# Block sums in small steps and on GpSimd, a first super divided by samples, and 18 more unread passes of TensorE

**Trace summary.** One profiled execution on the slowest core, in us unless ns is written; L12 is line 12 of the kernel. 1 busy time (PEld: TensorE's weight loads), 2 busy tenths in 40 slices (PEclk: granted clock), 3 DMA queues, 4 the chain that ended last, 5 costly groups with the idle time before them and its releaser, 6 DMA issues.

```text
span 878.5 us, 14776 instructions
## 1 busy us (share of the span) xinstructions
PE 844.0 (96%) x3608; PEld 671.3 (76%) x3608; DVE 828.7 (94%) x2475; ACT 717.6 (82%) x2366; POOL 731.7 (83%) x646
## 2 busy tenths in 40 slices
PE   2698999999999999999999999999999999999997
PEld 2376888788788878878887878878787887888875
DVE  3388999999999999999999999999999999999975
ACT  3478888898888889888888988888898888888861
POOL 6487989888898989888998989899888989877741
PEclk9899999999999999999999999999999999999999
DMA  5890532608063260806235080623508071350000
GB/s 182 172 214 4 133 39 69 103 12 158 4 141 31 77 95 18 154 4 150 21 88 84 19 153 4 151 21 93 78 19 153 4 163 8 87 81 1 1 1 0
DMA packets 100568, 65.63 MB, mean 75 GB/s; under 512 B 75137, under 2 KB 86145, under 8 KB 96514
## 3 DMA queue, kind: packets, MB, share of 16 engines
q1 hardware_dynamic: 94274, 58.91, 34.9%
q0 software_dynamic: 4096, 2.11, 1.5%
q10 hardware_dynamic: 2112, 3.67, 1.2%
HBM read 59.40 MB, written 5.26 MB: 74 GB/s over the span
## 4 chain that ended last, share of the span: by engine, by line
PE 89%; DVE 3%; SPq 2%; DMA 2%; issue 1%; ACT 1%; POOL 1%; ACTq 0%; DVEq 0%
PE P L837 26%; PE P L840 25%; PE P L841 25%; PE acc L831 3%; PE acc L830 3%; PE acc L832 3%; DVE acc L707 1%; SPq L377 1%; POOL gathered L401 1%; PE acc L817 1%; PE x_ps L864 1%; PE acc L822 1%; ACT t L522 1%; DMA x_dram<-x_sorted 1%; DMA R<-x_dram 0%
## 5 line engine op out<-in xcount | busy, mean ns | idle before, releaser
L522 ACT ACTIVATE t<-P,xT 128x128 f32<-128x128 f32 x2048 | 582.5, 383 | 72.4 <-PE P L841 63.5
L411 POOL TENSOR_TENSOR t<-t 128x512 f32<-128x512 f32 x384 | 513.9, 1338 | 93.6 <-ACT t L522 80.6
L707 DVE SCALAR_TENSOR_TENSOR acc<-P,xT,acc 128x128 f32<-128x128 f32 x1792 | 492.6, 337 | 5.1 <-PE P L841 4.5
L837 PE MATMUL P<-w_hi,u_hi 128*128 128x512 f32 x1024 | 408.4, 399 | 9.2 <-ACT t L522 5.3
L840 PE MATMUL P<-w_lo,u_hi 128*128 128x512 f32 x1024 | 400.9, 391 | 0.0
L841 PE MATMUL P<-w_hi,u_lo 128*128 128x512 f32 x1024 | 400.0, 391 | 0.0
L837 PEld LDWEIGHTS P<-w_hi,u_hi 128*128 128x128 f32 x1024 | 192.2, 188 | 66.7 <-ACT t L522 12.4
L841 PEld LDWEIGHTS P<-w_hi,u_lo 128*128 128x128 f32 x1024 | 192.3, 188 | 42.4
L840 PEld LDWEIGHTS P<-w_lo,u_hi 128*128 128x128 f32 x1024 | 192.3, 188 | 38.8 <-issue 1.0
L401 POOL DMA_INDIRECT gathered<-tables,rows x128 | 123.7, 967 | 21.3 <-issue 7.0
L492 ACT ACTIVATE z_hi<-zb 128x512 fp32r<-128x512 f32 x120 | 72.2, 602 | 41.8 <-DVE zb L640 41.0
(11 more groups left out here) (97 smaller groups left out, 321.6 us busy)
## 6 DMA issues: line engine op xcount, KB each, us to landing
R<-x_dram SPq DMA_DIRECT2D x60, 512.0 KB, 8.6
X<-x_dram SPq DMA_DIRECT2D x136, 64.0 KB, 4.5
X<-x_dram SPq DMA_DIRECT2D x60, 128.0 KB, 2.5
w_raw<-w ACTq DMA_DIRECT2D x8, 256.0 KB, 6.0
gathered<-tables,rows POOLq DMA_INDIRECT x128, 2.4
x_dram<-x_sorted SPq DMA_DIRECT2D x32, 64.0 KB, 1.8
x_plain<-gathered SPq DMA_DIRECT2D x16, 128.0 KB, 1.7
xT<-x_plain SPq DMA_DIRECT2D x16, 128.0 KB, 11.3
```

Of the source, the lines that this page charges most:

```text
L411: pool.tensor_tensor(total, total, t[:, s, k, :], ALU.add).then_inc(pool_step, 1)
L522: op = act.activation(t[:, b % 2, i, N * j:N * j + N], P[:, a % A_BANKS, N * j:N * j + N], ACT.Copy, scale=x_of(S, e, q, 4 * i + j))
L707: dve.scalar_tensor_tensor(at, P[:, bank_d(d), N * j:N * j + N], x_of(S, e, q, 4 * HALF + step), before, ALU.mult, ALU.add).then_inc(d_ste ...
L837: pe.matmul(dst, hi, w1_hi[:, columns], start=True, stop=False)
```

**Old kernel.**

- median of three runs: 882.14 us
- profiled execution: 880.27 us
- span of its core: 878.5 us
- mean granted TensorE clock: 0.992
- TensorE (PE) busy: 844.0 us (96%)
- VectorE (DVE) busy: 828.7 us (94%)
- GpSimd (POOL) busy: 731.7 us (83%)
- ScalarE (ACT) busy: 717.6 us (82%)
- chain that ended last, by engine: PE 89%; DVE 3%; SPq 2%; DMA 2%; issue 1%; ACT 1%; POOL 1%

**Computes.**

```python
e = jnp.stack([tbl_0[ids[:, 0]], ..., tbl_31[ids[:, 31]]], axis=1)   # 512 x 32 x 32
x0 = prev = e
for W in (filter_0, filter_1):                    # 1024 x 128 and 4096 x 128
    z = jnp.einsum('bhd,bmd->bhmd', x0, prev)
    z = z.reshape(b, h * m, d)
    cur = jax.nn.relu(jnp.einsum('bpd,pn->bnd', z, W[0]))
    prev = cur
    outs.append(cur)
z = jnp.sum(jnp.concatenate(outs, axis=1), axis=-1)    # 512 x 256
h = jnp.concatenate([z, dense_ctx], axis=1)
h = jnp.maximum(h @ W_top1 + b_top1, 0.0)
h = jnp.maximum(h @ W_top2 + b_top2, 0.0)
y = h @ W_top3
```

**Change tried.**

- Block sums: the two chains of a block are added for one block at a time (128 columns), after two steps of the next block. The chains are now kept for two blocks instead of two chunks; the step before the last leaves its result in the product's bank, which TensorE may overwrite only after the sum.
- The reduction of a super's blocks goes from VectorE to GpSimd, as three additions that halve the width (the last super's last chunk keeps its own additions on VectorE).
- The first super's chunks are divided by samples instead of by positions: its first chunk needs only the first four gathers, no sorting, and xT comes from the written x in two loads. The matrix ind gets two more patterns for it, written with eight more small transfers.
- TensorE's unread passes are 16, then 10 when the first half of x is written, then 8 when it is loaded.
- The splitting of the dense features and their weights moves from chunk 1 to chunk 3, and the places of the first layer's work between the tiles move.

```diff
-WARM_UP = 16
+
+WARM_UP = (16, 10, 8)
...
-CHAIN = 4 * HALF
+CHAIN = 4 * HALF + 1
+SUM = 4 * HALF
...
-Z1_AT = (1, 6, 10, 13)
-Z1_HI_AT = (3, 6, 10, 16)
-Z1_LO_AT = (4, 8, 11, 15)
+Z1_AT = (1, 4, 9, 14)
+Z1_HI_AT = (3, 6, 13, 16)
+Z1_LO_AT = (3, 7, 12, 17)
 Z16_AT = 15
 ROUND_AT = 19
-Z16_LO_AT = 17
-L1_AT = (10, 13, 20, 21, 23)
-U_HI_AT = 22
+Z16_LO_AT = 18
+L1_AT = (7, 12, 15, 22, 23)
+U_HI_AT = 23
 U_AT = 23
-U_LO_AT = 25
-S1_AT = {(0, 26): 0, (1, 15): 1}
+U_LO_AT = 24
+S1_AT = {(0, 27): 0, (1, 0): 1}
 
 
 SORT_AT = 5
-SUM_AT = 13
-POS_AT = 18
-RED_AT = 20
-
-CLOSE_AT = 24
-S2_AT = 27
+POS_AT = 15
+PARTS_AT = (17, 23, 27)
+
...
-    return CHAIN * block + step + 1
+
+    if block == BLOCKS * CHUNKS - 1 and step == SUM:
+        return CHAIN * (block + 1)
+    if step == SUM:
+        return CHAIN * (block + 1) + 2
+    if block == 0:
+        return step + 1
+    return CHAIN * block + step + (step >= 2)
...
-        acc = sb("acc", [128, 2, 2, BLOCKS * N])
+        acc = sb("acc", [128, 2, 2 * N])
+        sums = sb("sums", [128, 2, BLOCKS * N])
...
-            def write_sorted(S, e, written):
-
-                src = x_sorted[:, S % 2, e, :]
+            def write_x(S, e, src, written):
...
+            def load_xt0(e):
+                sp.dma_start(xT[:, 0, :, BLOCKS * e:BLOCKS * e + BLOCKS],
+                             x_rows(0, e, 0, [[BLOCKS, 128], [COLS, F], [1, BLOCKS]])).then_inc(xt0_loaded[e], 16)
...
-            sp.wait_ge(sorted_ready, 1)
-            write_sorted(0, 0, x0_written[0])
-            write_plain(0)
+            sp.wait_ge(gather_first[0], 16 * GATHERS // 2)
+            write_x(0, 0, gathered[:, 0, 0:COLS // 4], x0_written[0])
             sp.wait_ge(x0_written[0], 32)
             load_x0(sp, (0, 1))
-            load_xt(0)
-            write_sorted(0, 1, x0_written[1])
+            load_xt0(0)
+            sp.wait_ge(gather_first[1], 16 * GATHERS // 2)
+            write_x(0, 1, gathered[:, 0, COLS // 4:], x0_written[1])
...
+            load_xt0(1)
...
             sp.wait_ge(ind_written, 16)
-            diagonal = bass.AP(tensor=ind_dram.tensor, offset=ind_dram.offset, ap=[[4 * SB + 1, SB], [SB, 4]],
+            row = 3 * SB
+            diagonal = bass.AP(tensor=ind_dram.tensor, offset=ind_dram.offset, ap=[[4 * row + 1, SB], [row, 4]],
                                runtime_checks=ind_dram.runtime_checks)
-            sp.dma_start(diagonal, ones[:, :], allow_slow_non_contiguous=True).then_inc(ind_written, 16)
-            sp.wait_ge(ind_written, 32)
-            sp.dma_start(ind[:, :], ind_dram).then_inc(ind_loaded, 16)
+            sp.dma_start(diagonal, ones[:, 0:4], allow_slow_non_contiguous=True).then_inc(ind_written, 16)
+            for e in range(2):
+                for k in range(4):
+                    at = 32 * k * row + SB * (1 + e) + 8 * k + 4 * e
+                    diagonal = bass.AP(tensor=ind_dram.tensor, offset=ind_dram.offset + at, ap=[[8 * row + 1, 4], [row, 8]],
+                                       runtime_checks=ind_dram.runtime_checks)
+                    sp.dma_start(diagonal, ones[0:4, :], allow_slow_non_contiguous=True).then_inc(ind_written, 16)
+            sp.wait_ge(ind_written, 16 * 10)
+            sp.dma_start(ind[:, :, :].rearrange("p w s -> p (w s)"), ind_dram).then_inc(ind_loaded, 16)
...
+                done = gather_done[S % 2] if S else gather_first[j // (GATHERS // 2)]
...
+            def add_parts(S, step):
+
+                if S == 0:
+                    if step == 0:
+                        pool.wait_ge(pos_ready, 2)
+                        pool.tensor_tensor(pos[:, :, 0:2 * N], pos[:, :, 0:2 * N], pos[:, :, 2 * N:4 * N], ALU.add)\
+                            .then_inc(parts_step, 1)
+                    if step == 1:
+                        pool.wait_ge(parts_step, 1)
+                        pool.tensor_tensor(s2_parts[:, :, :], pos[:, :, 0:N], pos[:, :, N:2 * N], ALU.add).then_inc(parts_step, 1)
+                    return
+                last = S == SUPERS - 1
+                if step == 0 and not last:
+                    pool.wait_ge(pos_ready, 2 * S + 2)
+                    pool.tensor_tensor(pos[:, 0, :], pos[:, 0, :], pos[:, 1, :], ALU.add).then_inc(parts_step, 1)
+                if step == 1:
+                    if last:
+                        pool.wait_ge(pos_ready, 2 * S + 1)
+                    else:
+                        pool.wait_ge(parts_step, 3 * S)
+                    pool.tensor_tensor(pos[:, 0, 0:2 * N], pos[:, 0, 0:2 * N], pos[:, 0, 2 * N:4 * N], ALU.add)\
+                        .then_inc(parts_step, 1)
+                if step == 2:
+                    pool.wait_ge(parts_step, 3 * S if last else 3 * S + 1)
+                    pool.wait_ge(s2_summed, max(S - 1, 1))
+                    pool.tensor_tensor(s2_parts[:, S % 2, :], pos[:, 0, 0:N], pos[:, 0, N:2 * N], ALU.add)\
+                        .then_inc(parts_step, 1)
...
-                                pool.wait_ge(plain_written, 16 * (S + 1))
-                                pool.wait_ge(sorted_ready, S + 1)
+                                if S == 0:
+                                    pool.wait_ge(x0_written[0], 32)
+                                    pool.wait_ge(x0_written[1], 32)
+                                else:
+                                    pool.wait_ge(plain_written, 16 * S)
+                                    pool.wait_ge(sorted_ready, S)
                             gather(S + 2, BLOCKS * e + b % BLOCKS)
+                    if c > 0 and e == 0 and n in PARTS_AT:
+                        add_parts(S - 1, PARTS_AT.index(n))
+                    if c == CHUNKS - 1 and n in PARTS_AT:
+                        add_parts(S, PARTS_AT.index(n))
...
-                act.activation(u[:, :, m % 2, :], acc1[:, :].rearrange("p (s i) -> p s i", s=SB), ACT.Relu)\
-                    .then_inc(u_ready, 1)
+                if m < 2:
+                    dst, src = u[:, SB // 2 * m:SB // 2 * m + SB // 2, :, :].rearrange("p s e i -> p (s e i)"), acc1[:, :]
+                else:
+                    dst, src = u[:, :, m % 2, :], acc1[:, :].rearrange("p (s i) -> p s i", s=SB)
+                act.activation(dst, src, ACT.Relu).then_inc(u_ready, 1)
...
-                act.wait_ge(sum_ready, c + 1)
-                if c % 2 == 0:
-                    wait_count(act, parts_ready, c // 2)
-                act.activation(pos[:, c % 2, :], acc[:, c % 2, 0, :], ACT.Relu).then_inc(pos_ready, 1)
+                act.wait_ge(d_step, chain_count(BLOCKS * (c + 1) - 1, SUM))
+                wait_count(act, parts_step, 3 * (c // 2) - 1 if c % 2 == 0 else 0)
+                act.activation(pos[:, c % 2, :], sums[:, c % 2, :], ACT.Relu).then_inc(pos_ready, 1)
...
-            sort_x(0)
...
-                if e == 0:
-                    act.wait_ge(xt_loaded[S % 2], 16 * (S // 2 + 1))
+                if S == 0:
+                    act.wait_ge(xt0_loaded[e], 16)
+                elif e == 0:
+                    act.wait_ge(xt_loaded[S % 2], 16 * loads(S))
...
-                    if c == 1 and n == 4:
+                    if c == 3 and n == 4:
 
                         act.wait_ge(dense_in, 32)
                         act.activation(dense_parts[:, :], dense[:, :], ACT.Copy).then_inc(dense_hi_ready, 1)
-                    if c == 1 and n == 7:
...
-            def chain(b, which):
-
+                if S == 0:
+                    dst = s1[:, 0:SB].rearrange("p (k e j) -> p e k j", k=4, e=2)[:, half, :, :]
+                    src = u[:, few, :, :].rearrange("p (k j) e i -> p k j (e i)", k=4)
+                else:
+                    dst = s1[:, SB * S + SB // 2 * half:SB * S + SB // 2 * half + SB // 2]
+                    src = u[:, few, :, :].rearrange("p s e i -> p s (e i)")
+                dve.tensor_reduce(dst, src, AX.X, ALU.add).then_inc(s1_ready, 1)
+
+            def last_product(b):
+                return P[:, bank_d(HALF * b + HALF - 1), 3 * N:4 * N]
+
+            def block_sum(b):
                 q = b % BLOCKS
-                return acc[:, b // BLOCKS % 2, which, N * q:N * q + N]
...
                 S, e, q = place(b)
                 dve.wait_ge(d_ready, d + 1)
                 if i == 0:
-                    if (e, q) == (0, 0):
-                        dve.wait_ge(xt_loaded[S % 2], 16 * (S // 2 + 1))
-                    if q == 0:
-                        wait_count(dve, pos_ready, 2 * S + e - 1)
+                    if S == 0 and q == 0:
+                        dve.wait_ge(xt0_loaded[e], 16)
+                    if S > 0 and (e, q) == (0, 0):
+                        dve.wait_ge(xt_loaded[S % 2], 16 * loads(S))
                     dve.wait_ge(pool_step, ADDS * (b + 1))
                 for j in range(4):
                     step = 4 * i + j
-                    at = chain(b, j % 2)
+                    at = acc[:, b % 2, N * (j % 2):N * (j % 2) + N]
```

(167 more changed lines are left out.)

**Forecast.** The prediction took TensorE to set the pace in the steady part, with VectorE nearly as full. Savings of 6 + 4.5 + 0.8 + 5 + 1 = 17.3 us gave 865 us, in a range of 857 to 873.

**After the run.** The kernel now needs 4.0% more time.

The changed kernel takes 917.66 us (median of four runs, 916.74 to 918.19) against 881.89 us: a ratio of 1.0401, 95% interval 1.0381 to 1.0421, 4% slower. The profiled execution spans 915.4 us, at a mean granted TensorE clock of 0.976 (0.992 before).

A forecast was written before the change was run, and what follows sets the result against it.

The forecast's parts named there:

- The step that failed: GpSimd's three halving additions: 2.3 us per super, 35 us over 15 supers, to fit in the free tenth of its time.
- the third of a microsecond that was forecast for the last addition: Last of GpSimd's three halving additions per super: 0.33 us, after 1.34 and 0.67 us for the first two.
- The named way to end slower: Block sums hold an accumulation bank longer; TensorE waits 0.3 us in each of 128 blocks, 38 us, 903 us; slower: 0.02.
- A credit of 6 us: Steady part: a fifth of the 31 us of reductions leaving VectorE, for short waits hidden under TensorE's multiplications.
- 5.3 us were expected from the earlier first half of x and the clock: Head: 4.5 us from x waiting for four gathers instead of eight, 0.8 us from batches filling TensorE's idle gap.
- The dense split: Chunk 1: the 3.84 us wait for dense weights moves to a later chunk and VectorE work leaves; 5 us saved.
- The tail: End of the kernel: loses about 1 us of VectorE work.

**Why the prediction was wrong.**

The prediction said 865 us, faster by 17 us; the kernel became slower by 36 us.

**The main cause.** TensorE stands still in 14 of the 16 supers at the small multiplication that closes a super's column sums, because the last of GpSimd's three new additions, placed after tile 27, comes too late for the close after tile 30. The trace shows 25.3 us of such waits in TensorE's multiplications (up to 2.3 us each), and behind ten of them the granted clock is at its lower level for some 3 us. With the same three additions placed after tiles 17, 20 and 23 the kernel took 869.4 us instead of 917.7: the place alone is worth 48.3 us, more than the whole slowdown. With the additions left where they were and the close moved one super later it took 872.9 us. With the wait filled by unread passes, so that the clock did not fall, it took 903.5 us: of the 48.3 us, 14 are the clock and 34 the rest. 25.3 of these 34 are the waits themselves; VectorE and ScalarE stood still behind them too, but what the remaining 9 us are was not measured.

**The step that failed: GpSimd was weighed by its free time alone.** The prediction set 2.3 us of additions per super against the 21 us in 200 that GpSimd had free, and counted no cost. The amount was about right (1.30 + 0.74 + 0.46 = 2.5 us in the trace) and harmless: the kernel with the close one super later does all of it and is faster than before. What mattered was a deadline. TensorE takes three places, from tile 27 to tile 30, in about 2 us; GpSimd worked behind TensorE, and had an addition of 1.30 us and a gather of 0.96 us in its queue ahead of the 0.46 us that was waited for. The first super, whose last addition comes after tile 23, did not wait in the same trace (the addition ended at 106.2 us, the close began at 107.0 us). The places were in the diff, and the lag could have been read from the trace of before. There, at the same place of a chunk, TensorE starts tile 31, and so is past the place of the close, before GpSimd even begins the gather that stands ahead of the last addition:

```profile
419.00 0.39 PE L837 MATMUL P<-w_hi,u_hi 128*128 128x512 f32 x1
...
419.15 0.95 POOL L401 DMA_INDIRECT gathered<-tables,rows  x1 [0.15 <-ACT t L522]
```

The gather ends at 420.10 us. With the third of a microsecond that was forecast for the last addition, TensorE would have waited some 1.4 us from 419.00 us on, an estimate from these two rows; twelve of the 14 measured waits are 1.97 to 2.25 us.

**The named way to end slower was another.** The prediction's slow case was that the block sums hold a bank too long, 0.3 us in each of 128 blocks, 38 us in all. The waits of weight loads for those sums are 6.5 us in all. With the reduction back on VectorE and the small sums kept, the kernel took 885.0 us in one run, beside 881.4 for the kernel before: some such cost shows in that trace, where VectorE is full (13.8 us of waits, and 0.4 us more per super than before), but nothing like 38 us.

**The steady part.** A credit of 6 us was given for relieving VectorE, a fifth of the 31 us taken from it. Once the wait was away the net was about that: with the additions earlier, 876 multiplications run in 200 us instead of 866, some 8 us over the 700 us of the steady part, and a super takes 50.32 us instead of 50.89. That the size fits is in part luck, as it is the difference of two effects that the prediction did not tell apart. With the reduction left on VectorE, in one run, a super took 51.30 us; so taking it away gave about 1.0 us per super, and the small sums with the moved places of the first layer's work took 0.4 back. TensorE's busy time was no guide to this: 199.84 us of 200 with 866, 200.00 with 876. The Trainium skill, page "Trainium Kernel Development and Optimization", section "Performance Expectations", calls matmul busy time a bad metric for the distance to roofline, because matmuls are pipelined; this trace agrees, by those two numbers.

**The head.** 5.3 us were expected from the earlier first half of x and the clock. The first tile came 3.8 us sooner (28.91 us for 32.73), but one chunk later nothing of it was left. The second half of x landed too late: TensorE stood still for 3.03 us up to 36.69 us, its granted clock was 0.78 from 35 to 40 us, and the first tile of the next chunk started at 57.27 us, where it had started at 57.04. The prediction counted the start of the first tile and not the load that the next one waits for. Its size was off as well: it took the distance between the issues of two gathers, 5.4 us, for the distance between their landings. The fourth gather is issued 5.7 us before the eighth was, but its data took 4.84 us instead of 2.22, so that it landed 3.1 us sooner. This too stood in the trace of before, where the fourth gather took 4.3 us to land. Why the earlier gathers take longer was not tried. The unread passes did keep the granted clock at 1.00 (eight multiplications of the first layer in 3.67 us instead of 5.16), but taking the 18 away changed no time that could be measured.

**The dense split.** 5 us were expected from its move to a later chunk. The wait for the transfer went, behind which TensorE had stood still for 3.74 us. But in the later chunk VectorE's 3.63 us on the dense weights came right ahead of a product that TensorE needs: TensorE waited 4.0 us and worked at the lower clock behind it. The chunk that holds the split took 31.6 us before and 31.7 us after the change, and the same chunks without it 25.4 and 25.5: the cost moved and did not go. With the split put back to chunk 1 and the additions earlier, the time did not differ beyond the intervals (a ratio of 0.985 to 0.9927 to the kernel before, against 0.9805 to 0.9879 with the split in chunk 3), and the two chunks together took 56.8 us in the trace, against 57.2.

**The tail.** The 1 us expected there can't be told apart: from the first tile of the last super to the end it took 77.3 us before and 76.6 us with the additions earlier, and the faster steady part has its share in that.

**What to carry to other kernels.**

When work moves to an engine with free time, ask not only whether it fits, but when its result is due and what stands ahead of it in that engine's queue: the slack between the last operation and its consumer must cover the lag at that place. A tiny multiplication that waits in TensorE's stream stops everything behind it, and its wait may cost again through the clock; give it a result that is long done (an earlier place, or one round later). Issue times of transfers are not landing times: two gathers issued 5.7 us apart landed 3.1 us apart here. And an earlier start counts only if the next load keeps up with it: read the gain at the second chunk, not at the first tile.

**What was not expected of the hardware.**

A standstill of TensorE of about 2 us could bring the granted clock down to its lower level, 1.2 GHz, a moment later: after the wait from 434.42 to 436.43 us it was 0.53 from 437 to 440 us and multiplications started every 0.43 us instead of every 0.23 us. The length of the standstill alone did not decide it. Of twelve waits of 1.97 to 2.25 us ten were followed by such a fall and two were not, and in the kernel before the clock stayed at 1.00 behind a standstill of 3.74 us (64.00 to 67.74 us). Unread passes in the same waits kept the clock at 1.00 and saved 14.2 us in the whole kernel, though they did no work.

Operations on 32 partitions were no cheaper for VectorE: the two on the dense weights, 32 x 512 each, took 3.63 us together in the changed kernel and 2.68 us (0.68 and 1.97 us) in the kernel before, while one on 64 x 512 took 0.69 us just ahead of them. Two of GpSimd's 128 x 512 additions, running at the same time, took 2.97 us together, where the pairs before them, from 80 us on, took 2.67 to 2.69 us. What held VectorE there was not tried.
